# Attention by pairs of heads: where the row-maximum tiles and the offsets' chunks stand in TensorE's program

**Trace summary.** One profiled execution on the slowest core, in us unless ns is written; L12 is line 12 of the kernel. 1 busy time (PEld: TensorE's weight loads), 2 busy tenths in 40 slices (PEclk: granted clock), 3 DMA queues, 4 the chain that ended last, 5 costly groups with the idle time before them and its releaser, 6 DMA issues.

```text
span 3978.9 us, 48167 instructions
## 1 busy us (share of the span) xinstructions
PE 3855.5 (97%) x17552; PEld 2554.3 (64%) x17552; DVE 2007.5 (50%) x2704; ACT 1849.8 (46%) x1908; POOL 1619.6 (41%) x675
## 2 busy tenths in 40 slices
PE   6999999999995999999999999999999999989999
PEld 5888889889884455555555555555555555548887
DVE  5222222222213666666666666666666666654332
ACT  3211211211213666666666666666666666641111
POOL 1000000000000676677777777667777777750000
PEclk9999999999996999999999999999999999999999
DMA  5333333333236778877777777887877777735554
GB/s 206 106 137 139 109 136 134 115 130 136 101 115 155 150 176 175 172 176 176 172 175 172 171 170 174 175 173 170 177 178 170 174 171 173 168 109 189 192 190 158
DMA packets 522534, 631.46 MB, mean 159 GB/s; under 512 B 291772, under 2 KB 344380, under 8 KB 516600
## 3 DMA queue, kind: packets, MB, share of 16 engines
q1 hardware_dynamic: 500928, 603.39, 59.3%
q10 hardware_dynamic: 21432, 25.81, 2.7%
HBM read 362.48 MB, written 277.59 MB: 161 GB/s over the span
## 4 chain that ended last, share of the span: by engine, by line
PE 49%; ACT 9%; DMA 5%; issue 4%; DVE 1%; ACTq 0%; SPq 0%; POOL 0%; DVEq 0%; POOLq 0%
PE ps_s L1056 13%; PE ps_o L1070 10%; PE ps_y L1211 10%; PE aux L1018 10%; DMA den_d<-den 4%; ACT prob L791 4%; ACT shared L734 3%; PE ps_s L1038 3%; ACT offs L707 1%; PE aux L1089 1%; PE aux L999 1%; PE aux L1000 1%; DMA q_pair<-q_lo_d 0%; ACT den L749 0%; DMA offs<-proj_w_t 0%
## 5 line engine op out<-in xcount | busy, mean ns | idle before, releaser
L689 POOL TENSOR_TENSOR prob_sum<-prob_sum,prob 128x1024 f32<-128x1024 f32 x570 | 1379.9, 2446 | 242.0 <-ACT prob L791 241.9
L873 DVE TENSOR_REDUCE half_max<-aux 128x1 f32<-128x512 f32 x1504 | 1037.6, 691 | 526.6 <-PE aux L1018 523.1
L791 ACT ACTIVATE prob<-ps_s 128x1024 f32<-128x1024 f32 x768 | 777.1, 1025 | 681.4 <-PE ps_s L1056 647.2
L1070 PE MATMUL ps_o<-prob,v 128*64 128x512 f32 x3072 | 743.6, 605 | 0.0
L1018 PE MATMUL aux<-shared 128*128 128x512 f32 x1504 | 653.7, 435 | 2.0 <-DVE half_max L873 1.9
L1018 PEld LDWEIGHTS aux<-shared 128*128 128x128 f32 x1504 | 281.0, 187 | 332.8 <-issue 246.6
L1056 PE MATMUL ps_s<-q_pair,k_crossed 128*128 128x512 f32 x1536 | 492.4, 402 | 0.0
L670 POOL MEMSET offs<- 128x128 f32 x1 | 0.2, 205 | 1197.0 <-POOLq L67 1197.0
L1056 PE MATMUL ps_s<-q_biased,k_biased 128*128 128x512 f32 x1536 | 481.0, 394 | 0.0
L347 PE MATMUL ps_qkv<-x_hi,w_hi 128*128 128x512 f32 x1152 | 449.8, 390 | 9.6 <-issue 9.2
L347 PE MATMUL ps_qkv<-x_hi,w_lo 128*128 128x512 f32 x1152 | 449.0, 390 | 0.0
(11 more groups left out here) (85 smaller groups left out, 4086.2 us busy)
## 6 DMA issues: line engine op xcount, KB each, us to landing
q_hi_d<-out_slots SPq DMA_DIRECT2D x96, 256.0 KB, 2.1
q_lo_d<-out_slots SPq DMA_DIRECT2D x96, 256.0 KB, 2.3
k_hi_d<-out_slots SPq DMA_DIRECT2D x96, 256.0 KB, 2.1
k_lo_d<-out_slots SPq DMA_DIRECT2D x96, 256.0 KB, 2.3
v_d<-out_slots SPq DMA_DIRECT2D x128, 192.0 KB, 2.1
q_pair<-q_hi_d SPq DMA_DIRECT2D x48, 512.0 KB, 5.0
q_pair<-q_lo_d SPq DMA_DIRECT2D x48, 512.0 KB, 6.7
shared<-q_hi_d SPq DMA_DIRECT2D x48, 512.0 KB, 14.3
```

What stands on the lines that cost most here:

```text
L689: nc.gpsimd.tensor_tensor(prob_sum[:, e, :], prob_sum[:, e, :], prob[:, e, kb % SLOTS, :], ALU.add).then_inc(sums[e], 1)
L791: nc.scalar.activation(prob[:, e, kb % SLOTS, :], ps_s[:, e, :], ACT.Exp).then_inc(exp_done, 1)
L873: nc.vector.reduce_max(half_max[:, t:t + 1], aux[:, BANK[t] * HALF:(BANK[t] + 1) * HALF], AX_X).then_inc(max_done, 1)
L1070: mm = nc.tensor.matmul(ps_o[own[e], cols], v[s][:, kb, own[e]], prob[:, e, kb % SLOTS, cols], start=(kb == 0), stop=(kb == KB - 1))
```

**Old kernel.**

| what | value |
| --- | --- |
| time, median of 3 (lowest to highest) | 3981.12 us (3980.88 to 3983.16) |
| the profiled execution, its time | 3980.85 us |
| the profiled execution, its span | 3978.9 us |
| busy over the span: PE, DVE, ACT, POOL | 3855.5, 2007.5, 1849.8, 1619.6 us |
| 1400 to 3300 us (attention): PE, DVE, ACT, POOL busy | 1875.55, 1281.07, 1271.62, 1351.55 us |
| granted TensorE clock there | 1.00 of full speed |
| mean of a tile's reduction on VectorE (L873) | 691 ns |
| ScalarE's exponentials behind `den_d<-den`, 1400 to 3300 us | 24.2 us in 10 waits |
| ScalarE's exponentials behind score products, 1400 to 3300 us | 530.1 us in 391 waits |
| 3500 to 3550 and 3550 to 3600 us (last pair and after it): PE busy | 43.10 and 46.77 us |

**Reference program.**

```python
xn = _gn(x)                                  # 8 x 32 x 32 x 768
qkv = xn @ qkv_w.T + qkv_b                   # q, k, v: 8 x 12 x 1024 x 64
bias = rel_h_attn[..., :, None] + rel_w_attn[..., None, :]
scores = jnp.einsum('bnqd,bnkd->bnqk', q, k) * scale + bias
attn = jax.nn.softmax(scores, axis=-1)
out = jnp.einsum('bnqk,bnkd->bnqd', attn, v)
return x + out @ proj_w.T + proj_b
```

**Change tried.**

`TILE_AT` and `OFFS_AT` are replaced by one table `FILL`, and the score products are issued in single halves, so that a step has places 0 to 7 ahead of its eight score products and place 8 between the last of them and the products with V. Nothing stands behind the products with V. In each tuple "t0" is a tile in bank 0, "c2" chunk 2. The tiles of a step were 6, 3, 3, 3, 6, 6, 5, 0 and are 5, 4, 3, 4, 5, 6, 5, 0. The load of the row sums (`load_denominators`) is issued from SyncE's program and no longer from ScalarE's; the reciprocals are stored after step 4 and spread in step 5, in place of steps 5 and 6; the inversion comes two tiles earlier; the copy of chunk 3 comes ahead of step 3's first exponential. In the last pair the weights' loads come ahead of the attention output's, with a fifth slot in a buffer of V, and they are split by `WP_AT` and `FIRST_AT`, from step 2 on in place of step 1. The parts of the diff left out replace `% 4` by `% 5` for the slots, take `load_denominators` out of ScalarE's program, and turn `scores` into `score` for one half.

```diff
@@ -467,18 +467,22 @@
 
 
 
-        TILE_AT = (((0, 0), (1, 1), (2, 0), (3, 1), (4, 0), (5, 1)),
-                   ((0, 0), (1, 1), (3, 1)),
-                   ((1, 1), (3, 1), (5, 1)),
-                   ((1, 1), (3, 1), (5, 1)),
-                   ((0, 0), (1, 1), (2, 0), (3, 1), (4, 0), (5, 1)),
-                   ((0, 0), (1, 1), (2, 0), (3, 1), (4, 0), (5, 1)),
-                   ((0, 0), (1, 1), (2, 0), (3, 1), (4, 0)),
-                   ())
-        OFFS_AT = ((1, 2), (2, 0), (2, 4), (3, 3))
-        PER_STEP = [len(at) for at in TILE_AT]
+
+        FILL = (((0, "t0"), (1, "t1"), (3, "t0"), (5, "t1"), (7, "t0")),
+                ((0, "t0"), (1, "t1"), (3, "c0"), (4, "t1"), (8, "t1")),
+                ((0, "c1"), (1, "t1"), (6, "t1"), (8, "c2"), (8, "t1")),
+                ((0, "t1"), (0, "c3"), (3, "t1"), (7, "t0"), (8, "t1")),
+                ((0, "t0"), (1, "t1"), (3, "t0"), (5, "t1"), (7, "t0")),
+                ((0, "t1"), (1, "t0"), (3, "t1"), (5, "t0"), (7, "t1"), (8, "t0")),
+                ((0, "t1"), (1, "t0"), (3, "t1"), (5, "t0"), (7, "t1")),
+                ())
+        PER_STEP = [sum(what[0] == "t" for _, what in fill) for fill in FILL]
         FIRST_TILE = [sum(PER_STEP[:kb]) for kb in range(KB + 1)]
-        BANK = [bank for at in TILE_AT for _, bank in at]
+        BANK = [int(what[1]) for fill in FILL for _, what in fill if what[0] == "t"]
+
+        WP_AT = ((), (), (0, 1), (2, 3), (4,), (5,), (), ())
+        FIRST_AT = ((), (), (), (), (0, 1), (2,), (3, 4), (5,))
+        BEHIND_OFFS = FIRST_TILE[3] + 2
         MEMSETS = 3
 
         LOCAL_IN = 16 * 4
@@ -486,7 +490,8 @@
         H_SHIFTED = 16 * 4
 
 
-        wp_slots = [offs[:, 0, 0:C], offs[:, 1, 0:C], offs_low[:, 0, 0:C], offs_low[:, 1, 0:C]]
+        wp_slots = [offs[:, 0, 0:C], offs[:, 1, 0:C], offs_low[:, 0, 0:C], offs_low[:, 1, 0:C],
+                    v[0][:, :, :].rearrange("p k d -> p (k d)")[:, 0:C]]
         wp_hi, wp_lo = (shared[:, i * CB * C:(i + 1) * CB * C].rearrange("p (k n) -> p k n", k=CB) for i in range(2))
 
         def pairs(engine, pair):
@@ -580,8 +585,12 @@
                 sp.wait_ge(o_done, n + 1)
                 sp.dma_start(o_pairs[n], o[:, :]).then_inc(o_stored, 16)
 
+            def load_denominators(n):
+                sp.wait_ge(den_stored, 16 * (n + 1))
+                sp.dma_start(den_cols[:, :], den_scratch.rearrange("e (p j) -> (e p) j", j=2 * T // P)).then_inc(den_in, 16)
+
             def load_wp(k):
-                sp.dma_start(wp_slots[k % 4], proj_w_t[k * P:(k + 1) * P, :]).then_inc(wp_in[k % 4], 16)
+                sp.dma_start(wp_slots[k % 5], proj_w_t[k * P:(k + 1) * P, :]).then_inc(wp_in[k % 5], 16)
 
             sp.wait_ge(memsets, 1)
             for a, table in enumerate(rel_tables):
@@ -643,6 +652,15 @@
                     store_o(n - 2)
                 if more:
                     store_h(n + 2, s, 0)
+                if n == NIT - 1:
+                    sp.wait_ge(pv_done, KB * n)
+                    for k in range(5):
+                        load_wp(k)
+                    sp.wait_ge(o_stored, 16 * (NIT - 3))
+                    out_first.load(sp)
+                if positive(n):
+                    load_denominators(n - 1)
+                if more:
                     shift_h(n + 2, s, 0)
                     store_h(n + 2, s, 1)
                     sp.wait_ge(w_lo_done, 4 * (n + 2))
@@ -651,14 +669,8 @@
                     shift_h(n + 2, s, 1)
                     load_h_high(n + 2, s)
                 if n == NIT - 1:
-                    sp.wait_ge(o_stored, 16 * (NIT - 3))
-                    sp.wait_ge(pv_done, KB * n)
-                    out_first.load(sp)
-                    for k in range(4):
-                        load_wp(k)
-                    for k in range(4, CB):
-                        sp.wait_ge(wp_lo_done, k - 3)
-                        load_wp(k)
+                    sp.wait_ge(wp_lo_done, 1)
+                    load_wp(5)
                 if before(n, NIT - 1):
                     load_max_rows(n + 1, 1 - s)
             pairs(sp, pair)
...
@@ -796,14 +804,16 @@
                 for kb in range(KB):
                     if kb == 2 and more:
                         copy_offs(n + 2, 1)
+                    if kb == 3 and more:
+                        copy_offs(n + 2, 3)
                     exp(n, kb, 0)
-                    if kb in (1, 3) and more:
-                        copy_offs(n + 2, 0 if kb == 1 else 3)
+                    if kb == 1 and more:
+                        copy_offs(n + 2, 0)
                     if kb == 5 and positive(n):
-                        store_reciprocals(n - 1)
-                    if kb == 6 and positive(n):
                         spread_reciprocals(n - 1)
                     exp(n, kb, 1)
+                    if kb == 4 and positive(n):
+                        store_reciprocals(n - 1)
                     if kb == 0 and before(n, NIT - 1):
                         copy_k(n + 1, 1 - s)
                     if kb == 0 and positive(n):
@@ -813,11 +823,11 @@
                         store_denominators(n - 1)
                     if kb == 2 and more:
                         copy_offs(n + 2, 2)
-                    if n == NIT - 1 and 0 < kb < KB - 1:
-                        copy_wp(kb - 1)
-                        out_first.split_hi(act, kb - 1)
-                    if kb == 2 and positive(n):
-                        load_denominators(n - 1)
+                    if n == NIT - 1:
+                        for k in WP_AT[kb]:
+                            copy_wp(k)
+                        for k in FIRST_AT[kb]:
+                            out_first.split_hi(act, k)
                     if kb == 5 and before(n, NIT - 1):
                         copy_q(n + 1, 1 - s, (i + 1) % 3)
                     if kb == 6 and more:
...
@@ -920,51 +930,56 @@
                 more = before(n, NIT - 2)
                 last = isinstance(n, int) and n == NIT - 1
 
-                def tiles(first, end):
+                t = 0
+
+                def tiles(count):
+                    nonlocal t
                     if before(n, NIT - 1):
-                        for t in range(first, end):
+                        for _ in range(count):
                             row_max(n + 1, t)
+                            t += 1
+
+                def low(e, half):
+                    if before(n, NIT - 1):
+                        w_low(n + 1, 1 - i % 2, e, half)
+
+                def offs_rest(c):
+                    if more:
+                        h_low(n + 2, c)
 
                 for kb in range(KB):
-                    first, end = FIRST_TILE[kb], FIRST_TILE[kb + 1]
-                    low = lambda e, half: w_low(n + 1, 1 - i % 2, e, half) if before(n, NIT - 1) else None
                     if kb == 0:
-                        tiles(first, first + 5)
+                        tiles(5)
                         low(0, 0)
-                        tiles(first + 5, end)
                     elif kb == 1:
-                        tiles(first, first + 2)
-                        if more:
-                            h_low(n + 2, 0)
-                        tiles(first + 2, end)
+                        tiles(3)
+                        offs_rest(0)
+                        tiles(1)
                         low(0, 1)
+                    elif kb == 2:
+                        tiles(1)
+                        offs_rest(1)
+                        tiles(2)
+                        offs_rest(2)
                         low(1, 0)
-                    elif kb == 2:
-                        tiles(first, first + 1)
-                        if more:
-                            h_low(n + 2, 1)
-                        tiles(first + 1, first + 2)
+                    elif kb == 3:
+                        tiles(1)
+                        offs_rest(3)
+                        tiles(3)
                         low(1, 1)
-                        tiles(first + 2, end)
-                        if more:
-                            h_low(n + 2, 2)
-                    elif kb == 3:
-                        tiles(first, first + 2)
-                        if more:
-                            h_low(n + 2, 3)
-                        tiles(first + 2, end)
                     elif kb == 4:
-                        tiles(first, first + 5)
+                        tiles(3)
                         if positive(n):
                             invert_denominators(n - 1)
-                        tiles(first + 5, end)
+                        tiles(2)
                     else:
-                        tiles(first, end)
+                        tiles(PER_STEP[kb])
                     if last and kb > 0:
                         last_sum(kb)
-                        if kb > 1:
-                            split_wp(kb - 2)
-                            out_first.split_lo(dve, kb - 2)
+                        for k in WP_AT[kb]:
```

(64 more changed lines are left out.)

**After the run.** New time over old: 1.0089, so slower.

The changed kernel takes 4017.91 us (median of 4, 4017.89 to 4018.48), the kernel before 3981.07 us: ratio 1.0089, interval 1.0077 to 1.0102. It is slower by 37 us, where a gain of 26 us had been predicted.

A forecast was written before the change was run, and what follows sets the result against it. TensorE was taken to bound the kernel; 1.0 + 0.1 - 0.5 - 0.2 = 0.4 us a pair, times 47 = 19 us, plus 6 us and a little from the last pair, gave 3955 us, range 3933 to 3977.

The forecast's parts named there:

- five tiles: Five tiles a pair, moved from behind the products with V to between score products, save 5 x 0.20 = 1.0 us a pair.
- the row sums' reload: Leaving ScalarE's queue, where 10 of 40 pairs waited for it with TensorE held some 0.4 us, saves 0.1 us a pair.
- new waits: Tight places for two banks, with VectorE at 0.69 us a tile, were estimated to cost 0.5 us a pair.
- the last pair: TensorE's 6.90 us stand for an exponential behind the weights' copies mostly goes: 6 us, plus a little before the projection.
- A tile behind the products with V: On TensorE it costs 0.43 us, from its start to the following products' start, against 0.23 us between score products.
- the tight spots: Six tiles ahead of the products with V in step 5, the tile behind chunk 2, chunk 3 right after it.
- The last tile of step 6: Moved ahead of the last score product, it loses its 0.23 us again through ScalarE's path to the next pair.
- The named way to the other side: ScalarE's queue stands for reciprocals, VectorE for sums through SyncE's queue: 1.0 us a pair, 4003 us; slower given 0.08.

**Why the prediction was wrong.**

The prediction was 3955 us, 1.0 us a pair gained from five tiles, 0.1 from the row sums' reload, 0.5 lost to new waits and 0.2 in step 7, and 6 us gained in the last pair. The change made the kernel slower: 4017.9 against 3981.1 us.

The main cause: TensorE's tiles (the products for the next pair's row maxima, written to two banks of `aux`) wait for VectorE, which must reduce a tile before its bank is written again, and the change put tiles and chunks nearer together on a bank than VectorE's in-order work allows. A hidden distance is the time from one of TensorE's products to the next when nothing waits, 0.23 us between two score products. By the two traces the time beyond the hidden distances rose from 1.1 to 3.1 us a pair, 2.0 us, while the products themselves shrank by 1.0 us; 0.97 us a pair times 47 is 46 us (44 by the division of the spans), of which the last pair gave 7 back. Two edits to the changed kernel show it: with one 1.9 us piece of VectorE's work moved out of the way of step 3's first tile it took 3999.3 us, with the tiles of three steps spread evenly 3983.9 us, and with both 3967.2 us. That is 51 us less than the changed kernel and 14 less than the kernel before, although all tiles stay ahead of the products with V. Some 11 of the 34 us that the even spacing gave are not VectorE's: they are 0.24 us a pair at the end of step 7, on ScalarE's path. The other 23 and the 19 us of the moved piece make 42 us, against the 44 us by which the 47 pairs had grown; half of the 14 us comes from the last pair and the output projection.

Step by step:

- A tile behind the products with V costs 0.43 us against 0.23 between score products: right. Two such tiles put back (into the kernel with both edits) lengthened their steps by 0.20 and 0.19 us; that kernel took 62.5 us more in all, since one of the two tiles made step 1 wait 0.95 us for VectorE. This is the gain of 1.0 us a pair that the kernel's products show.
- The new places bring 0.5 us a pair of new waits: this step failed. The net growth of waits apart from step 7 was 1.8 us a pair, from 0.5 to 2.3. The prediction took VectorE's 0.69 us a tile as the load of a bank and named the tight spots, steps 2, 3 and 5, but it sized them by the reductions alone. Three things were missing. First, the pieces of column offsets in VectorE's program, which were moved by the diff too: one of 1.93 us ahead of step 3's first reduction made 0.8 us of that step's 1.0 us of waits, and the next one, of 2.1 us, holds the third tile of step 4 (0.3 us). Second, the price of a near miss: a tile that comes 0.02 us late has its weight load no longer hidden, which makes 0.12 us; read from the distances in the timeline there are such near misses in steps 0, 1, 2, 5 and 6, together 0.9 us a pair. Third, the first of these pieces takes 1.93 us where it now stands, in place of 1.05 (below).
- The last tile of step 6 costs its 0.23 us again, as ScalarE's path starts later: right. Step 7 rose by 0.24 us, and with that tile behind the last score product (in the kernel with three steps' tiles spread evenly) it fell back by 0.24.
- The row sums' reload gives 0.1 us a pair: right in direction, too small. With the reload, the reciprocals and the inversion put back together the changed kernel took 4034.1 us, 16 us more, 0.34 us a pair; how much of that is the reload's alone was not measured. The copy of chunk 3 had been moved ahead of the exponential, and with the reload back it waits for the stored sums 38 times from 1400 to 3300 us, where the exponential had waited 10 times.
- The last pair gives 6 us and a little: right, 7.1 us from the last pair to the end. The wait of 6.90 us for an exponential fell to 3.05 us, and the one ahead of the projection from 3.23 to 1.02 us.
- The named way to the other side, ScalarE held for the reciprocals and VectorE for the sums through SyncE's queue, was not what happened: with both put back the kernel got slower, not faster.

What stays open: the near misses in steps 1, 2 and 5 (0.3, 0.1 and 0.2 us a pair) are read from the timeline and were not tested by an edit, and whether another order of VectorE's work removes step 3's last 0.2 us and the wait in step 4 was not tried.

**What to carry to other kernels.**

When work is moved within an in-order engine's stream, write down for each shared buffer when its consumer gets to it, with everything else that stands in the consumer's queue, not only the consumer's time for that buffer: a VectorE instruction of 2 us between two uses of a bank cost 0.8 us here, a bad place on TensorE 0.2 us. Give each reuse a margin, since on TensorE even a wait near zero exposed part of a weight load, here 0.1 us each. Filler that stands on a chain through another engine belongs behind the instruction that starts this chain, not ahead of it.

**What the hardware showed that was not expected.**

The pieces of column offsets (L859), all of one shape with both inputs in SBUF, take 1.05 us or about 2 us (2.4 us in one of the variants), by what GpSimd does meanwhile. VectorE's timeline and GpSimd's, both of the kernel after:

```profile
2027.22 1.05 DVE L859 TENSOR_TENSOR q_biased<-offs_low,shared 32x512 fp32r<-32x512 f32 x1
...
2034.12 1.07 DVE L859 TENSOR_TENSOR q_biased<-offs_low,shared 32x512 fp32r<-32x512 f32 x1
...
2041.78 1.93 DVE L859 TENSOR_TENSOR q_biased<-offs_low,shared 32x512 fp32r<-32x512 f32 x1
...
2047.51 2.08 DVE L859 TENSOR_TENSOR q_biased<-offs_low,shared 32x512 fp32r<-32x512 f32 x1
```

```profile
2024.19 2.41 POOL L701 TENSOR_TENSOR prob_sum<-prob_sum,prob 128x1024 f32<-128x1024 f32 x1
2035.79 4.74 POOL L698 TENSOR_TENSOR prob_sum<-prob 128x1024 f32<-128x1024 f32 x2 [9.19 <-PE aux L1102]
2040.49 5.43 POOL L701 TENSOR_TENSOR prob_sum<-prob_sum,prob 128x1024 f32<-128x1024 f32 x2
2046.37 5.41 POOL L701 TENSOR_TENSOR prob_sum<-prob_sum,prob 128x1024 f32<-128x1024 f32 x2 [0.45 <-ACT prob L799]
2052.23 4.71 POOL L701 TENSOR_TENSOR prob_sum<-prob_sum,prob 128x1024 f32<-128x1024 f32 x2 [0.45 <-ACT prob L799]
```

The two short ones fall into GpSimd's idle 9.19 us; the two long ones overlap its additions, and those take 5.43 and 5.41 us for two instead of 4.71. Of the 157 pieces from 1400 to 3300 us the 79 that fall into GpSimd's pauses take 1.03 to 1.09 us, and the 78 that run under its additions 1.92 to 2.08 us. The reductions, whose only input is `aux`, take 0.69 us either way. The change moved a piece out of that idle stretch: in the attention stretch the mean rose from 1275 to 1529 ns a piece, and the scaling of the output (L908, both inputs in SBUF as well), now earlier, from 1756 to 3179 ns. That makes 0.25 x 4 + 1.4 = 2.4 us more of these instructions a pair, though the second part, the scaling, falls in step 7, where no tile waits. The Trainium skill, page "SBUF — State Buffer", section "Who interferes with whom", says that a VectorE instruction with two SBUF inputs contends with a GpSimd instruction that reads SBUF, and that a reduction on this chip does not; the trace agrees with both, at 1.05 against 1.9 to 2.4 us and at 0.69 us with or without GpSimd at work.
